# Sums of the up weights moved into ScalarE's waits, a fourth slot for them, two tiles quantised ahead instead of four

## The edit

The number of tiles quantised ahead goes from four to two, and the late tiles start at steps 1, 5, 10, 15, 20, 25. The sums get an eighth buffer, which is the place of tile 6's transform (`fx[6]`), as a fourth slot for the sums 11 to 23; tile 6's transform waits for the sum 23. Sums are put at other points of ScalarE's program: one more ahead of the context, one behind output chunk 13, more between the transforms. TensorE turns tile 0 ahead of the last transform, and the order of chunks, slots and waits of the second reading is adapted (four slots up to chunk 9, six from chunk 13).

```diff
-EARLY = 4
-LATE = {4: 1, 5: 8, 6: 15, 7: 22}
+EARLY = 2
+LATE = {2: 1, 3: 5, 4: 10, 5: 15, 6: 20, 7: 25}
...
         wst = [at(o, D) for o in (155648, 163840, 147456, 106496, 65536,
-                                  184448, 176256)]
+                                  184448, 176256, 49152)]
...
             if kind == "ua":
-                return (0, 1)[j % 2] if j < 8 else (0, 1, 6)[(j - 8) % 3]
+                return (0, 1)[j % 2] if j < 8 else \
+                    (0, 1, 6, 7)[j % 4] if j < 24 else (0, 1, 6)[j % 3]
             if kind == "uq":
-                return (0, 1, 2, 3, 4, 5)[j % 6]
-            return (2, 0, 1)[(j + (32 if kind == "dq" else 0)) % 3]
+                return (0, 1, 2, 3)[j % 4] if j < 8 else \
+                    (0, 1, 4, 2, 3, 5)[(j - 8) % 6]
+            return (j + (32 if kind == "dq" else 0)) % 3
...
                 elif s >= 2:
-                    gp.wait_ge(a_w.sem, a_w["abs", 0, s - 2 if s < 10
-                                            else s - 3])
+                    last = max(r for r in range(s)
+                               if place("ua", r) == place("ua", s))
+                    gp.wait_ge(a_w.sem, a_w["abs", 0, last])
                 load("ua", s, wup_d[sum_of(s)])
...
-                elif j < 6:
-                    gp.wait_ge(v_z.sem, v_z["q", j - 2])
+                elif j == 10:
+                    gp.wait_ge(v_z.sem, v_z["q", 2])
+                elif j == 13:
+                    gp.wait_ge(v_z.sem, v_z["q", 3])
                 else:
-                    park(j - 6)
+                    last = max(r for r in range(j)
+                               if place("uq", r) == place("uq", j))
+                    while parked <= last:
+                        park(parked)
+                        parked += 1
                 load("uq", j, wup_d[j])
...
             had(("f", 6))
+            flipq(0)
             had(("z", 7))
-            for t in range(EARLY):
-                flipq(t)
+            flipq(1)
             wsum(0)
...
+                        if it == ("f", 6):
+                            ve.wait_ge(a_w.sem, a_w["abs", 0, 23])
...
             residual(0)
-            biggest(0)
             z7 = slot_of(("f", 7))
             low(halves(("z", 7))[1][:, :], z7[:, :], ("z", 7))
+            biggest(0)
             norm(0)
             butterfly(("f", 6), fx[6])
             norm(1)
             butterfly(("z", 7), fx[7])
-            for t in range(2, EARLY):
-                norm(t)
...
+            sums(1)
             se.wait_ge(v_at.sem, v_at["consts"])
...
                     sums(1)
+                if it == ("o", 13):
+                    sums(1)
             high(("f", 5))
             blocks(("f", 4))
             sums(2)
             mean_high()
-            sums(1)
+            sums(2)
             high(("f", 6))
             query_high()
             blocks(("f", 5))
+            sums(2)
+            blocks(("m", 0))
+            sums(2)
+            moments(0)
+            blocks(("f", 6))
             sums(1)
-            blocks(("m", 0))
+            root(0)
+            moments(1)
             sums(1)
-            blocks(("f", 6))
-            moments(0)
-            root(0)
+            ints(0)
+            root(1)
             sums(1)
             blocks(("z", 7))
-            moments(1)
-            ints(0)
-            root(1)
-            sums(2)
-            for t in range(2, EARLY):
-                moments(t)
-                ints(t - 1)
-                root(t)
-                sums(2)
-            ints(EARLY - 1)
+            sums(1)
+            ints(1)
             sums(NFCH)
```

More of the change, by code:

```diff
@@ L319, in build_program @@
         d_x = [sig(f"d_x{i}") for i in range(NXS)]
-        d_ws = [sig(f"d_ws{i}") for i in range(7)]
+        d_ws = [sig(f"d_ws{i}") for i in range(8)]
         d_pk = [sig(f"d_pk{i}") for i in range(4)]
@@ L378, in place @@
             if kind == "ua":
-                return (0, 1)[j % 2] if j < 8 else (0, 1, 6)[(j - 8) % 3]
+                return (0, 1)[j % 2] if j < 8 else \
+                    (0, 1, 6, 7)[j % 4] if j < 24 else (0, 1, 6)[j % 3]
             if kind == "uq":
-                return (0, 1, 2, 3, 4, 5)[j % 6]
-            return (2, 0, 1)[(j + (32 if kind == "dq" else 0)) % 3]
+                return (0, 1, 2, 3)[j % 4] if j < 8 else \
+                    (0, 1, 4, 2, 3, 5)[(j - 8) % 6]
+            return (j + (32 if kind == "dq" else 0)) % 3
         def sum_of(s):
-            return s + 3 if s < 29 else (0, 1, 2)[s - 29]
+            return (s + 2) % 32
         def chunk(kind, j):
@@ L394, in here @@
             if kind == "uq" and j < 2:
-                kind, j = "ua", 29 + j
+                kind, j = "ua", 30 + j
             return d_ws[k].sem, d_ws[k][kind, j]
@@ L512, in gpsimd_prog @@
                     gp.wait_ge(v_at.sem, v_at["cl", NH - 1])
+                elif s == 11:
+                    gp.wait_ge(p_at.sem, p_at["v", NCH - 1])
                 elif s >= 2:
-                    gp.wait_ge(a_w.sem, a_w["abs", 0, s - 2 if s < 10
-                                            else s - 3])
+                    last = max(r for r in range(s)
+                               if place("ua", r) == place("ua", s))
+                    gp.wait_ge(a_w.sem, a_w["abs", 0, last])
                 load("ua", s, wup_d[sum_of(s)])
@@ L521, in park @@
                     out=wup_park[j], in_=upsb[j % 4][:, :]), j)
+            parked = 0
             for j in range(2, NFCH):
@@ L528, in gpsimd_prog @@
                     gp.wait_ge(v_s.sem, v_s["z", 7])
-                elif j < 6:
-                    gp.wait_ge(v_z.sem, v_z["q", j - 2])
-                else:
-                    park(j - 6)
+                elif j == 10:
+                    gp.wait_ge(v_z.sem, v_z["q", 2])
+                elif j == 13:
+                    gp.wait_ge(v_z.sem, v_z["q", 3])
+                else:
+                    last = max(r for r in range(j)
[3 more added lines that the diff above has]
+                        parked += 1
                 load("uq", j, wup_d[j])
             for j in range(32):
[L536 to L543, removed]
+                if j < 4:
+                    while parked <= (26, 27, 29, 31)[j]:
+                        park(parked)
+                        parked += 1
+                if j >= 3:
                     gp.wait_ge(a_w.sem, a_w["abs", 1, j - 3])
@@ L1600, in wabsum @@
                 se.wait_ge(*here(kind, j))
-                if m == 0 and 29 <= j < 31:
+                if m == 0 and j >= 30:
                     out = absd[:, :]
-                    if j == 30:
-                        se.wait_ge(a_w.sem, a_w.seen["abs", 0, 29])
+                    if j == 31:
+                        se.wait_ge(a_w.sem, a_w.seen["abs", 0, 30])
                 a_w.up(se.activation(
```

## The program it belongs to

```python
def act_quant(x, bits):
    qb = float(2 ** (bits - 1) - 1)
    scale = qb / jnp.clip(jnp.max(jnp.abs(x), axis=-1, keepdims=True), EPS, None)
    return jnp.clip(jnp.round(x * scale), -qb, qb) / scale

def weight_quant(w):
    scale = jnp.clip(jnp.mean(jnp.abs(w)), EPS, None)
    return jnp.clip(jnp.round(w / scale), -1.0, 1.0) * scale

def hbitlinear(x, w, bits):              # fwht: Walsh-Hadamard transform
    return jnp.einsum('bsd,fd->bsf', act_quant(fwht(x), bits), weight_quant(w))

def _L0_ffn_ref(hidden_states, w_up, w_down):
    h = hbitlinear(hidden_states, w_up, ACT_BITS)
    h = jnp.square(jax.nn.relu(h))
    return hbitlinear(h, w_down, ACT_BITS)

x = _layernorm(x + _L0_attn_ref(x, ...))
x = _layernorm(x + _L0_ffn_ref(x, L0_ffn_w_up, L0_ffn_w_down))
```

## Baseline

| what | before |
|---|---|
| median of 3 runs | 1376.52 us (1376.14 to 1378.7) |
| the profiled execution's own time | 1370.03 us |
| its span, slowest core | 1368.4 us |
| spans of the cores | 1352.9 to 1368.4 us |
| TensorE busy | 995.2 us (73%) |
| VectorE busy | 810.0 us (59%) |
| ScalarE busy | 793.2 us (58%) |
| DMA | 341.33 MB, mean 249 GB/s |
| loads of up weights | 62 of 1024 KB, 7.3 to 10.0 us each to landing |
| parking of up weights | 32 stores and 96 loads of 256 KB |

### Profiler output for the unedited kernel

One profiled execution on the slowest core, in us unless ns is written; L12 is line 12 of the kernel. 1 busy time (PEld: TensorE's weight loads), 2 busy tenths in 40 slices (PEclk: granted clock), 3 DMA queues, 4 the chain that ended last, 5 costly groups with the idle time before them and its releaser, 6 DMA issues.

```text
span 1368.4 us, 21687 instructions; the slowest of 8 cores (1352.9 to 1368.4 us)
## 1 busy us (share of the span) xinstructions
PE 995.2 (73%) x7475; PEld 652.9 (48%) x7475; DVE 810.0 (59%) x1120; ACT 793.2 (58%) x1034; POOL 135.5 (10%) x243
## 2 busy tenths in 40 slices
PE   2772555555665668776227777999999999999995
PEld 0221454555655633332125554777766664444442
DVE  0001777546875466678537664877777899454235
ACT  2224898566875555544868764776765652324731
POOL 1011011111000000000123320100000000100000
PEclk9996777666887889989669888999999999999998
DMA  8998899998658987762599985887974743945314
GB/s 273 338 337 280 280 335 310 309 324 258 183 192 289 319 307 264 300 243 93 189 315 337 332 310 173 282 294 264 296 257 157 232 170 111 324 165 182 108 74 172
DMA packets 63531, 341.33 MB, mean 249 GB/s; under 512 B 7728, under 2 KB 7984, under 8 KB 34352
## 3 DMA queue, kind: packets, MB, share of 16 engines
q0 software_dynamic: 32368, 200.03, 43.1%
q1 hardware_dynamic: 31056, 139.91, 31.0%
HBM read 322.61 MB, written 17.83 MB: 249 GB/s over the span
## 4 chain that ended last, share of the span: by engine, by line
PE 41%; DMA 21%; DVE 14%; ACT 12%; issue 11%; DVEq 0%; ACTq 0%; SPq 0%; POOL 0%; POOLq 0%
PE pb L877 16%; DMA mem<-x_far 13%; PE pb L811 11%; PE pb L826 6%; DVE mem L905 4%; DMA mem<-wv 4%; ACT mem L1517 3%; DMA mem<-xo_t 2%; ACT mem L1503 2%; PE pb L596 2%; PE pb L739 2%; PE pb L598 1%; PE pb L600 1%; ACT mem L1638 1%; DMA mem<-wup 1%
## 5 line engine op out<-in xcount | busy, mean ns | idle before, releaser
L596 PE MATMUL pb<-mem 128*128 128x104 bf16 (+3 forms) x992 | 210.5, 258 | 174.5 <-DVE mem L905 165.3
L811 PE MATMUL pb<-mem 128*128 128x256 bf16 x2048 | 248.7, 280 | 33.2 <-ACT mem L1638 25.5
L905 DVE SCALAR_TENSOR_TENSOR mem<-mem 128x2048 bf16<-128x2048 f32 (+2 forms) x82 | 176.6, 2164 | 138.0 <-ACT mem L1517 137.4
L811 PEld LDWEIGHTS pb<-mem 128*128 128x128 fp8e4 x2048 | 203.6, 100 | 74.9 <-issue 37.9
L877 PE MATMUL pb<-mem 128*128 128x512 fp8e4 x1024 | 221.5, 379 | 0.0
L596 PEld LDWEIGHTS pb<-mem 128*128 128x128 bf16 x992 | 120.1, 121 | 192.4 <-issue 185.6
L598 PE MATMUL pb<-mem 128*128 128x104 bf16 (+3 forms) x992 | 211.2, 259 | 0.0
L600 PE MATMUL pb<-mem 128*128 128x104 bf16 (+3 forms) x992 | 210.7, 259 | 0.0
L1517 ACT ACTIVATE mem<-mem 128x2048 bf16<-128x2048 f32 (+2 forms) x81 | 145.1, 1802 | 80.5 <-DMA mem<-wv 32.8
L1503 ACT ACTIVATE mem<-mem 128x1440 f32<-128x1440 f32 x80 | 112.2, 1403 | 119.3 <-DMA mem<-x_far 119.3
L1638 ACT ACTIVATE mem<-mem 128x2048 fp8e4<-128x2048 f32 x64 | 127.3, 1993 | 71.3 <-DVE mem L1150 71.3
(11 more groups left out here) (148 smaller groups left out, 1120.0 us busy)
## 6 DMA issues: line engine op xcount, KB each, us to landing
mem<-wdn POOLq DMA_DIRECT2D x64, 1024.0 KB, 7.3
mem<-wup POOLq DMA_DIRECT2D x62, 1024.0 KB, 10.0
mem<-x_far POOLq DMA_DIRECT2D x80, 720.0 KB, 9.0
mem<-wup_park SPq DMA_DIRECT2D x96, 256.0 KB, 4.7
mem<-wq SPq DMA_DIRECT2D x16, 1024.0 KB, 12.0
mem<-wk_t SPq DMA_DIRECT2D x16, 1024.0 KB, 10.8
mem<-wv SPq DMA_DIRECT2D x16, 1024.0 KB, 10.0
mem<-wo SPq DMA_DIRECT2D x16, 1024.0 KB, 8.5
```

Of the source, the lines that this page charges most:

```text
L596: te.matmul(out, lh, rh, start=first, stop=False, skip_group_check=skip)
L811: mm = te.matmul(pb[b][:, 0:256], ups[n % 4][:, cc * 128:(cc + 1) * 128], xq[:, q * 4096 + cc * 256:q * 4096 + cc * 256 + 256], start=(cc ...
L905: v_s.up(ve.scalar_tensor_tensor(dst, src, 1.0, halves(it)[0][0:dst.shape[0], 0:dst.shape[1]], AX.bypass, AX.subtract), it)
```

## On the chip

New time over old: 0.9904, so faster.

| what | before | after |
|---|---|---|
| median | 1377.61 us (4 runs) | 1364.51 us (4 runs) |
| ratio, 95% interval | | 0.9904 (0.9884 to 0.9923) |
| profiled execution's own time | 1370.03 us | 1364.39 us |
| span, slowest core | 1368.4 us | 1362.8 us |
| ScalarE, VectorE busy | 793.2, 810.0 us | 793.2, 810.0 us |

The kernel is 13.1 us faster. The profiled execution of before was some 6 us quicker than the timed ones, so the two spans differ by only 5.6 us; stages are therefore compared by their lengths, as means over the eight cores.

The account below looks back on a forecast made before the run. Two engines' work and the DMA take turns as the limit, with the up-projection's first quarter tied to sum 28. 30 - 5 - 8 - 3 = 14 us faster gave 1363 us, between 1350 and 1376.

Parts of the forecast that it names:

- The gain of 30 us: Before the up-projection's first quarter: sum 28 done at 660 us instead of 690.6, by earlier sums and tiles 2, 3 leaving.
- "Some 5 us" for the two more chunks fetched around 500 us: Around 500 us, where an 18.23 us transfer holds the chain: two more chunks cost some 5 us; 2 MB take 6.
- The 11 us charged to the first pass: First quarter of the up-projection: 8 us for two tiles' moments and integers on ScalarE, 3 for four quantising slots, not six.
- The other side: ScalarE limits the first quarter, tiles stall TensorE: 20 us; fetches delay output projection by 15; 1382 us; slower with 0.14.

## Review

### Why the prediction came out right, and where its terms were off

The forecast was 1363 us, between 1350 and 1376, as 30 us gained and 16 given back; measured were 1364.51 us, 13.1 us less than before. The range held and the main gain was the one named. That the sum came so close is partly luck: the output projection cost 6.2 us more than was charged, and a return of 3.7 us between two passes, which the forecast did not have, made up for part of it.

**The gain of 30 us was right in size and half right in cause.** It said that no sign can be made before the last absolute sum, that the first pass hangs on the sum with index 28, and that this sum would come 30 us earlier. From the first moments (ScalarE's first step of the layer norm) to the end of that sum it took 58.7 us before and 28.1 after, means over the cores: 30.6 us. The forecast credited both the sums' earlier places and the two tiles that leave the stretch. With the sums moved alone this stage was 35.2 us long, with the tiles moved alone 53.2. So the main cause of the outcome is that 23 instead of 18 sums, with their loads, are done before the first moments: with that part alone (it holds the fourth slot too) the kernel took 1365.28 us (ratio 0.9909 to before), and with the tiles' part alone 1.0012 of the time before. The fourth slot is no part of the gain: without it, and with the sums and the tiles where the change put them, that stage took 28.3 us and the kernel 1358.95. The new places alone, with neither the slot nor the tiles, were not run.

**"Some 5 us" for the two more chunks fetched around 500 us was too small.** The projection's stage grew by 11.2 us. ScalarE's split of tile 1's transform input, which starts when that input has landed, came 6.9 us later after the context's bias; without the fourth slot, which leaves one extra chunk, it came 3.3 us later; with the chunks held back until that split, and thus one less there than before, it came 2.6 us earlier than before, and the kernel took 1357.88 us. The forecast priced 2 MB at the full rate (6 us) and then allowed for a share of 0.81 over 60 us; but the slack lay behind the transfer on the chain, not beside it. Windows of the kernel before, core 1 (the last but one figure is the DMA share), cover the transfer and the rest of the 60 us:

```profile
500.66:518.90 18.24, 16.19 (x74) 7.14 (x72) 5.79 (x3) 3.82 (x2) 0.44 (x1) 0.98 0.98 323
518.90:560.00 41.10, 31.02 (x128) 13.10 (x129) 29.63 (x26) 24.82 (x21) 1.58 (x3) 0.87 0.72 270
```

It also counted only those two chunks: the delay grew from 6.9 us at tile 1 to 10.7 where ScalarE begins to split the attention's mean row, and with the chunks held it was still 3.2 there. So something later in the projection costs some us as well; whether that is the loads of the further sums or their 2 us each on ScalarE was not separated. The Trainium skill ("DMA: Bandwidth & Descriptors", section "SWDGE vs HWDGE vs iDMA") says that transfers issued from GpSimd and from SyncE use different queues of the same DMA engines, which take turns; that agrees with a load on SyncE's queue that goes from 18.23 to 23.92 us when GpSimd's queue carries more.

**The 11 us charged to the first pass were right in size, and by luck.** They were 8 us for two more tiles on ScalarE and 3 for four slots instead of six. From the first sign to the end of the last it took 125.0 us before and 136.0 after. ScalarE's busy time in it rose by 5.9 us (102.5 to 108.4), its waits for VectorE by 2.1, those for TensorE fell by 1.6, and 4.8 us of waits for stores are new. The number of slots was not the cause of these: loads had been put behind waits for tiles 2 and 3, and the stores of signs stand in the same queue. With those waits gone, and only four slots in the whole pass, the signs waited for no store and the pass was 4.5 us shorter. (Up to the last relu the pass grew by 14.0 us, but the 3.0 us by which that relu moved away from the last sign lie beside the chain of waits.)

**A return of 3.7 us at the end of the pass was missed.** The change's new order of stores and down-weight loads puts no load of 1024 KB just ahead of the last store of signs, for which the second pass waits: from the last sign to the second pass it took 9.9 instead of 13.6 us, of which the store gave 2.4 (3.42 instead of 5.86 us from its issue to that of the reload). The order of those issues stood in the whole diff, and the wait for that store in the chain of waits of before. With this return, moving the tiles pays for itself and no more. Against the kernel with the sums moved alone, the changed one saved 7.1 us ahead of sum 28, lost 10.4 up to the last sign and got 3.6 back.

**The other side** (the first pass bound by ScalarE, 20 us, and the projection later by 15) did not come: these were 11.0 and 11.2 us.

### What to carry to other kernels

Work that hangs on loads is moved into waits together with its loads: where the loads stayed late, as with the tiles moved alone, clearing the engine gained nothing. But a load that is issued earlier than its reader needs it can land on a transfer of the chain, so its issue is tied to the end of that transfer. In a queue that carries loads and stores, a load that must wait for a late event holds the stores behind it, and a large load issued ahead of the last small store delays the next stage: look for both in the queue's own idle time.

### What the runs showed of the hardware

- Where the DMA was nearly full (a share of 0.98 to 1.00 during the transfer), each extra chunk of 1.05 MB on another queue moved a waiting load by about 3.3 us: one by 3.3, two by 6.9, and one chunk less brought it 2.6 us forward. That is about the time of a chunk at the 332 GB/s seen in two stretches with a share of 1.00 (1.05 MB / 332 GB/s = 3.2 us). The Trainium skill ("DMA: Bandwidth & Descriptors", section "Specifications") gives about 358 GB/s of memory bandwidth for a core; the stretches of 23 to 40 us read here with a share of 0.99 or 1.00 moved 324 to 340 GB/s, which is below that.
- A store of 256 KB took 3.41 us from its issue to landing behind another store of its size, and 6.04 and 8.06 us behind a load of 1024 KB issued 1 to 3 us ahead of it in the same queue. The eight kernels divide by it: 9.9 to 10.7 us from the last sign to the second pass without such a load, 13.5 to 16.2 with one.
